# The end of a graph layer's dense part and its expert routing, in three parts of tiles in place of two

### What is the reference?

```python
# y = layernorm(xn + attention @ Wo + bo) * gamma + beta ;  x = x + gcn(xn) + y
# x = x + _L1_ffn_ref(_layernorm(x))
E, G, TOPK_G, K, SCALE, CAP = 64, 8, 4, 8, 2.5, 1024
scores = jax.nn.sigmoid(x2 @ gate_w.T)
s = (scores + gate_b).reshape(T, G, E // G)
group_scores = jax.lax.top_k(s, 2)[0].sum(-1)          # 8 groups of 8 experts
top_groups = jax.lax.top_k(group_scores, TOPK_G)[1]    # 4 groups stay
s = jnp.where(gmask[..., None], s, -jnp.inf).reshape(T, E)
idx = jax.lax.top_k(s, K)[1]                           # 8 experts for each token
w = jnp.take_along_axis(scores, idx, axis=1)
w = w / w.sum(-1, keepdims=True) * SCALE
pos = (jnp.cumsum(oh, axis=0) * oh).sum(-1) - 1        # a token's place at its expert, cut at CAP
h = silu(xb @ w1) * (xb @ w3); yb = h @ w2             # for each expert
```

### What does the change do?

Ten tiles go by three parts (4, 4, 2). TensorE's stream places the turns, gate products and score turns of parts 0 and 1 between the dense products of the last two tiles; VectorE takes `choose(0)` ahead of the eviction of the last `out` tiles and `weigh(0)`, `keep(0)` ahead of the last `gcn` tiles. The four best groups are marked by replacing them (`match_replace`), not by their indices. The running sums of earlier tiles' choices, made on VectorE before, become matmuls with a vector of ones into PSUM, in both layers. The two halves of the block table share their short operations, and its broadcast matmuls use bf16. The last part's gates are split on VectorE. Two products are no longer cut at 500 columns, since a part has at most 500.

```diff
-TB = [(0, 6), (6, NT)]
+TB = [(0, 4), (4, 8), (8, NT)]
 TC = [(c0 // NP, (c0 + cn) // NP) for c0, cn in CH]
-GATE_CH = [[(0, 500), (500, 250)], [(750, 500)]]
...
+    def turned_and_gated(b):
+        for t in range(*TB[b]):
+            pr.add(("turn", 3, t), "act")
+        pr.add(("gate", b), "act")
+
+    for t0, t1 in TB[:2]:
         for t in range(t0, t1):
             pr.add(("out", t), "dve")
         for t in range(t0, t1):
             pr.add(("gcn", t), "dve")
-    for b, (t0, t1) in enumerate(TB):
-        for t in range(t0, t1):
-            pr.add(("turn", 3, t), "act")
-        for c in range(len(GATE_CH[b])):
-            pr.add(("gate", b, c), "act")
-        pr.add(("score", b), "act")
-    for key in (("pos", 0), ("load1",), ("pos", 1), ("table1",)):
+    turned_and_gated(0)
+    pr.add(("out", NT - 2), "dve")
+    pr.add(("score", 0), "act")
+    pr.add(("out", NT - 1), "dve")
+    turned_and_gated(1)
+    pr.add(("pos", 0), "dve")
+    pr.add(("gcn", NT - 2), "dve")
+    pr.add(("score", 1), "act")
+    pr.add(("gcn", NT - 1), "dve")
+    turned_and_gated(2)
+    pr.add(("score", 2), "act")
+    for key in (("pos", 1), ("load1",), ("pos", 2), ("table1",)):
...
-            for b, (t0, t1) in enumerate(TB):
+            for b, (t0, t1) in enumerate(TB[:2]):
...
+            mean_free(XN, yr, 0, u_ready)
+            mean_free(XN, X, 0, xn_ready)
+            mean_free(XN, yr, 1, u_ready)
+            turned_part(0)
+            mean_free(XN, X, 1, xn_ready)
+            gates(0)
+            scores(0)
+            turned_part(1)
+            gates(1)
+            mean_free(XN, yr, 2, u_ready)
+            scores(1)
+            mean_free(XN, X, 2, xn_ready)
+            turned_part(2)
+            gates(2)
+            scores(2)
...
+                V.tensor_copy(m.before16, m.before_m)
+                V.tensor_copy(m.ident16, ident[:, :])
+                link(V.memset(m.ones16, 1.0))
...
-            def add_sum(m, mask, t0, t1):
-
-                e = m.experts
-                link(V.tensor_copy(m.chosen[:, t0 * e:t1 * e], mask))
-                for t in range(t0 + 1, min(t1 + 1, NT)):
-                    link(V.tensor_tensor(m.earlier[:, t * e:(t + 1) * e], m.earlier[:, (t - 1) * e:t * e],
-                                         m.chosen[:, (t - 1) * e:t * e], ALU.add))
-                dve.sem_inc(stage, 1)
...
-                for h in range(-(-m.blocks // 128)):
-                    ex, done, first, past = (m.bcols[:, 4 * h + i:4 * h + i + 1] for i in range(4))
-                    b = lane[:, h:h + 1]
-                    link(V.tensor_scalar(m.junk, now, b, 0.0, ALU.is_le, ALU.add, accum_out=ex))
-                    link(V.scalar_tensor_tensor(out=m.junk, in0=now, scalar=b, in1=m.nblk, op0=ALU.is_le,
-                                                op1=ALU.mult, accum_out=done))
-                    link(V.tensor_tensor(first, b, done, ALU.subtract))
-                    link(V.tensor_scalar(past, ex, float(m.experts), float(64 * SB), ALU.is_ge, ALU.mult))
-                    link(V.scalar_tensor_tensor(out=first, in0=first, scalar=float(SB), in1=past, op0=ALU.mult,
-                                                op1=ALU.add))
-                    link(V.tensor_scalar(ex, ex, float(m.experts - 1), None, ALU.min))
+                halves = -(-m.blocks // 128)
+                ex, done, first, past = (m.bcols[:, 2 * i:2 * i + halves] for i in range(4))
+                b = lane[:, 0:halves]
+                for h in range(halves):
+                    V.tensor_scalar(m.junk, now, b[:, h:h + 1], 0.0, ALU.is_le, ALU.add, accum_out=ex[:, h:h + 1])
+                    link(V.scalar_tensor_tensor(out=then, in0=now, scalar=b[:, h:h + 1], in1=m.nblk, op0=ALU.is_le,
+                                                op1=ALU.mult, accum_out=done[:, h:h + 1]))
+                link(V.tensor_tensor(first, b, done, ALU.subtract))
+                link(V.tensor_scalar(past, ex, float(m.experts), float(64 * SB), ALU.is_ge, ALU.mult))
+                V.scalar_tensor_tensor(out=m.bcols16[:, 2:2 + halves], in0=first, scalar=float(SB), in1=past,
+                                       op0=ALU.mult, op1=ALU.add)
+                link(V.tensor_scalar(m.bcols16[:, 0:halves], ex, float(m.experts - 1), None, ALU.min))
...
+                link(V.memset(by_tile(g8, 8)[:, :, TOPG:], 3e38))
                 for t in range(n):
-                    last = V.max_index(gi[:, 8 * t:8 * t + 8].bitcast(U32), g8[:, 8 * t:8 * t + 8],
-                                       gs[:, 8 * t:8 * t + 8])
+                    last = V.match_replace(gm[:, 8 * t:8 * t + 8], g8[:, 8 * t:8 * t + 8], gs[:, 8 * t:8 * t + 8], -3e38)
                 link(last)
-                link(V.tensor_copy(g8, gi.bitcast(U32)))
-                i8 = iota8[:, :].rearrange("p (a e) -> p a e", a=1).to_broadcast([NP, n, 8])
-                gmv, gsv, g8v = by_tile(gm, 8), by_tile(gs, 8), by_tile(g8, 8)
-                link(V.tensor_tensor(gmv, i8, g8v[:, :, 0:1].to_broadcast([NP, n, 8]), ALU.is_equal))
-                for j in range(1, TOPG):
-                    link(V.tensor_tensor(gsv, i8, g8v[:, :, j:j + 1].to_broadcast([NP, n, 8]), ALU.is_equal))
-                    link(V.tensor_tensor(gmv, gmv, gsv, ALU.add))
-
-                link(V.tensor_scalar(gm, gm, 1e30, -1e30, ALU.mult, ALU.add))
...
+                link(V.tensor_scalar(gm, gm, -2e38, -1e30, ALU.is_gt, ALU.mult))
...
+            def split(b):
+
+                gate = sel_cols(*TB[b])
+                parts = [m1.routes[:, :, TB[b][0]:TB[b][1], i] for i in range(3, 6)]
+                for i in range(3):
+                    link(V.tensor_copy(parts[i], gate))
+                    if i < 2:
+                        link(V.tensor_tensor(gate, gate, parts[i], ALU.subtract))
...
             mixed(*TB[0])
-            passed(*TB[0])
-            joined(*TB[0])
+            finished(*TB[0])
             mixed(*TB[1])
-            passed(*TB[1])
-            joined(*TB[1])
+            finished(*TB[1])
             choose(0)
+            mixed(*TB[2])
             weigh(0)
             keep(0)
+            finished(*TB[2])
             choose(1)
+            weigh(1)
+            keep(1)
+            choose(2)
+            dve.wait_ge(L["iota1"], 16)
 
 
             def last_part():
-                weigh(1)
-                keep(1)
+                weigh(2)
+                keep(2)
+                dve.wait_ge(routes_filled, (NT + 2) * 2)
+                split(2)
 
             block_table(m1, "1", CAP, last_part)
...
-            def ranks(m, key, at, width):
-
-                p = bank(key)[0:NP, 0:width]
-                mm(p, before16, m.chosen[:, at:at + width], start=True, stop=False)
-                mm(p, ones16.to_broadcast([NP, NP]), m.earlier[:, at:at + width], start=False, stop=True
-                   ).then_inc(product_done, 1)
-
-            def load_and_table(m, layer, between=None):
+            def earlier_tiles(p, m, t0, t1, tiles, start, stop):
+
+                last = None
+                for t in tiles:
+                    at = max(t + 1, t0)
+                    last = mm(p[:, (at - t0) * m.experts:(t1 - t0) * m.experts], m.ones16.to_broadcast([NP, NP]),
+                              m.chosen[:, t * m.experts:(t + 1) * m.experts].rearrange("p (a e) -> p a e", a=1)
+                              .to_broadcast([NP, t1 - at, m.experts]), start=start and t == tiles[0],
+                              stop=stop and t == tiles[-1], skip_group_check=True)
+                return last
+
+            def ranks(m, key, t0, t1, there):
+
+                p = bank(key)[0:NP, 0:(t1 - t0) * m.experts]
+                earlier_tiles(p, m, t0, t1, range(t0), True, False)
+                if there:
+                    pe.wait_ge(stage, there)
+                mm(p, m.before16, m.chosen[:, t0 * m.experts:t1 * m.experts], start=(t0 == 0), stop=False,
+                   skip_group_check=True)
+                earlier_tiles(p, m, t0, t1, range(t0, t1 - 1), False, True).then_inc(product_done, 1)
...
-                mm(p, ones16.to_broadcast([NP, 128]), m.chosen[:, (NT - 1) * m.experts:], start=True, stop=False)
-                mm(p, ones16.to_broadcast([NP, 128]), m.earlier[:, (NT - 1) * m.experts:], start=False, stop=True
-                   ).then_inc(product_done, 1)
+                for t in range(NT):
+                    if t == (TB[2][0] if m is m1 else 0):
+                        pe.wait_ge(stage, there)
+                    last = mm(p, m.ones16.to_broadcast([NP, 128]), m.chosen[:, t * m.experts:(t + 1) * m.experts],
+                              start=(t == 0), stop=(t == NT - 1))
+                last.then_inc(product_done, 1)
...
+            for t0, t1 in TB[:2]:
                 for t in range(t0, t1):
-                    last = nc.tensor.transpose(p[0:NP, E1 * (t - t0):E1 * (t - t0 + 1)],
```

(130 more changed lines are left out.)

66 lines of the change are left out of this document (28 added, 38 removed).

### What did one profiled run look like?

How to read it: one execution, slowest core, us unless ns; L and a number is a source line. 1 busy time by engine, 2 the same in 40 slices (tenths; PEclk the granted TensorE clock), 3 DMA queues, 4 the chain that set the end, 5 groups by cost and what they waited for, 6 DMA issues and landing times.

```text
span 1684.9 us, 25487 instructions
## 1 busy us (share of the span) xinstructions
PE 1497.9 (89%) x6301; PEld 780.4 (46%) x6302; DVE 924.0 (55%) x2813; ACT 323.5 (19%) x639; POOL 470.0 (28%) x328
## 2 busy tenths in 40 slices
PE   3888999999996795998999359999999999999993
PEld 1334445845446563545544125555555555555551
DVE  7565433233333565446946856666666666666662
ACT  2231211010001122212112212222222222222220
POOL 0000000000000342002331135555555555555553
PEclk9979999999995797999999669999999999999997
DMA  7000001110005356011043018798888998998776
GB/s 248 1 1 1 1 1 51 51 62 13 0 1 211 108 170 198 28 52 46 1 155 100 25 36 220 192 257 209 226 201 227 264 316 244 294 287 198 199 199 104
DMA packets 141826, 218.79 MB, mean 130 GB/s; under 512 B 11764, under 2 KB 82251, under 8 KB 141420
## 3 DMA queue, kind: packets, MB, share of 16 engines
q1 hardware_dynamic: 113340, 148.67, 27.0%
q0 software_dynamic: 28432, 69.42, 19.0%
HBM read 178.40 MB, written 45.83 MB: 133 GB/s over the span
## 4 chain that ended last, share of the span: by engine, by line
PE 83%; DVE 8%; issue 2%; DMA 2%; DVEq 1%; ACT 1%; POOL 1%; SPq 0%; POOLq 0%; ACTq 0%
PE ps L1866 24%; PE ps L1792 14%; PE ps L1882 12%; PE ps L1719 8%; PE ps L1850 3%; PE ps L2002 3%; PE ps L2080 2%; PE ps L1954 2%; PE ps L1956 2%; PE ps L1874 2%; PE ps L1841 2%; PE ps L1764 1%; PE ps L1750 1%; DMA T<-layer_norm_rows,small 1%; DVE H L1350 1%
## 5 line engine op out<-in xcount | busy, mean ns | idle before, releaser
L1866 PE MATMUL ps<-AT,T 128*128 x872 | 395.5, 596 | 1.0 <-ACT T L801 0.9
L1866 PEld LDWEIGHTS ps<-AT,T 128*128 128x128 f32 x872 | 158.3, 192 | 159.7 <-issue 159.7
L1882 PE MATMUL ps<-AT,T 128*128 x432 | 203.3, 593 | 0.0
L1103 DVE TENSOR_TENSOR T<-W 125x1280 bf16<-125x1280 bf16 x113 | 168.6, 1492 | 0.0
L693 POOL DMA_INDIRECT out<-T,W x54 | 87.0, 1610 | 145.5 <-DVE T L1140 135.5
L693 POOL DMA_INDIRECT layer_norm_rows<-T,W x54 | 85.7, 1587 | 130.6 <-DVE T L1140 123.4
L1349 DVE TENSOR_SCALAR H<-H,X 125x125 f16<-125x125 f16 x207 | 52.5, 253 | 105.0 <-PE ps L2002 97.0
L705 POOL CAST H<-cols 125x80 bf16<-125x80 f32 x1 | 0.3, 321 | 389.6 <-PE ps L1719 389.6
L1792 PE MATMUL ps<-W,T 128*125 128x512 f32 x240 | 105.2, 593 | 2.8 <-DVE T L1545 2.3
L663 POOL DMA_INDIRECT T<-layer_norm_rows,W x56 | 97.5, 1742 | 31.6 <-issue 16.1
L807 ACT ACTIVATE T<-ps 128x256 f32<-128x256 f32 x109 | 41.9, 384 | 335.7 <-PE ps L1866 335.7
(11 more groups left out here) (369 smaller groups left out, 2201.7 us busy)
## 6 DMA issues: line engine op xcount, KB each, us to landing
AT<-in_w SPq DMA_DIRECT2D x192, 512.0 KB, 6.2
W<-in_w1e SPq DMA_DIRECT2D x8, 512.0 KB, 4.7
W<-in_w2e SPq DMA_DIRECT2D x8, 512.0 KB, 6.0
X<-in_x SPq DMA_DIRECT2D x10, 250.0 KB
layer_norm_rows<-XN SPq DMA_DIRECT2D x10, 250.0 KB
layer_norm_rows<-in_zeros_d SPq DMA_DIRECT2D x9, 256.0 KB, 5.8
T<-in_x SPq DMA_DIRECT2D x10, 224.0 KB
XN<-expert_rows SPq DMA_DIRECT2D x10, 224.0 KB
```

The costliest lines, as they stand in the source:

```text
L1103: V.tensor_tensor(m.hot[j], m.iota128.rearrange("p (a s) -> p a s", a=1).to_broadcast([NP, NT, SB]), m.shifted[j].rearrange("p (t a) -> p ...
L1866: last = mm(p, xt_[j][:, k * 128:(k + 1) * 128], weights(e, k * m.width, m.width), start=(m.gated and k == 0), stop=(k == KD - 1))
L1882: last = mm(psum[B_Y[j]][:, :], htb[j][:, c * 128:(c + 1) * 128], weights(e, KD * m.width + c * D, D), start=(c == 0), stop=(c == 1))
```

### What were the times without the change?

| what | value |
|---|---|
| median of 3 runs | 1686.87 us |
| the profiled execution: own time, span | 1686.79 us, 1684.9 us |
| mean granted TensorE clock | 0.942 |
| TensorE busy | 1497.9 us (89%) |
| VectorE busy | 924.0 us (55%) |
| ScalarE busy | 323.5 us (19%) |
| GpSimd busy | 470.0 us (28%) |
| TensorE's share of the chain that ended last | 83% |

### What was predicted before the run?

With TensorE nearly still, one chain through VectorE was taken to set the end of the second layer's routing. 14.5 us there and about 1.5 us in the first layer made 16 us: 1671 us, 1664 to 1679 us in 8 of 10 cases.

### Did it help?

Faster: a run takes 0.77% less time than it did.

| | before | after |
|---|---|---|
| median of 7 runs | 1686.39 us | 1674.69 us |
| lowest to highest | 1685.98 to 1687.16 us | 1665.41 to 1681.33 us |
| profiled execution: own time, span | 1686.79, 1684.9 us | 1673.12, 1671.3 us |
| mean granted TensorE clock | 0.942 | 0.944 |
| TensorE, VectorE busy | 1497.9, 924.0 us | 1497.5, 931.7 us |

The ratio after to before is 0.9923, with a 95% interval of 0.9898 to 0.9948: 13 us less, between 9 and 17. The predicted 1671 us lies 4 us from the median, inside the predicted range. What was added up to get there did not hold in its largest term.

A forecast was written before the change was run, and what follows sets the result against it.

The forecast's parts named there:

- up to the second layer's table: Second layer, last dense product to table: part 0's choosing, weighing and keeping move under the last four products; 9 us won.
- from the table to the loop: Second layer, table to block loop: shared short operations take 1.5 us off, the split on VectorE should be 4 us shorter.
- in the first layer: First layer's routing: it loses its nine small additions, about 1.5 us.
- The step that failed: Second layer's table start: near 952 us in the trace against 961.51 us before, 9 us won.
- first product to end of last: Second layer's dense products: with turning and gating of eight tiles ahead of it, the last gcn product ends near 931 us.
- last tiles' norm: Second layer, after the last gcn product: 6 us for the norm of the last tiles.
- choose(1), weigh(1), keep(1): Second layer, after the last tiles' norm: 10 us for these steps, beside which TensorE gates the last two tiles.
- choose(2), to the table: Second layer, just ahead of the table: 4 us for choosing for the last two tiles.
- The way to end slower: Second layer's last products and gates take twice as long at TensorE's low clock: 1691 us; slower by over 0.2%: 0.04.

### Why was the prediction right in its total and wrong in its parts?

The prediction was 16 us less, 1671 us. It counted 9 us won up to the second layer's table, 5.5 us from the table to the loop, and 1.5 us in the first layer. Measured were 11.7 us less at the median, 1674.69 us, in the range of 1664 to 1679 us. By the traces only 2.4 us were won up to the second layer's table (at a like clock), 4.4 us behind it and 2.6 us in the first layer: 9.4 us. The profiled executions are 13.6 us apart in span; what they show beyond these steps lies in stretches that the change does not touch, and that this brought the total so near is luck.

**The main cause of the gain is fewer and shorter steps on VectorE's routing chain in both layers, not the interleaving of gates with the dense products.** With the sums of earlier tiles on TensorE and the shorter table alone, the kernel took 1678.0 us against 1685.76 us. With the choice by replacement and the split on VectorE added, but two parts and all gates behind the last product, it took 1671.01 us, where the whole change took 1674.12 us in the same rounds. From the first dense product to the loop that kernel needs 122.5 us, the changed one 123.0 us, and the kernel before 128.3 or 129.8 us. Step by step in the traces of the kernels with two parts, sums and table brought 2.6 us in the first layer, 2.6 us up to the second layer's table (at a like clock) and 0.9 us behind it, the replacement 2.2 us and the split on VectorE 1.6 us: 9.9 us, against 9.4 us for the whole change.

**The step that failed: the table would start about 101 us after the first dense product instead of 110.5 us.** The changed kernel's table starts after 109.7 us. The terms, predicted (they add up to 100 us) and measured in its trace:

| term | predicted | measured |
|---|---|---|
| first product to end of last | 80 us | 85.3 us (842.60 to 927.88) |
| last tiles' norm | 6 us | 7.9 us (to 935.75) |
| choose(1), weigh(1), keep(1) | 10 us | 11.6 us (to 947.39) |
| choose(2), to the table | 4 us | 4.9 us (to 952.33) |

The first term is the largest miss. On TensorE the gates of eight tiles, moved ahead of the last product, cost two times about 6.3 us (turning 1.9, a wait of 0.9 for ScalarE's eviction, the product 3.5), the score turns and place matmuls between the products another 1.5 us, and the slow start at the low clock 1.6 us, shown by the two traces of before. So the last product ended 85.3 us after the first, 15 us later than in the kernel with two parts (70.5 us).

Even so it was not the last product that held the chain, as the prediction had it, but VectorE. With part 0's choosing, weighing and keeping and the norm between them it was free for the last two tiles only 85.7 us after the first product (928.29 us), and it evicted the last product 2.8 us after its end. From its first choice at 910.46 us to the table at 952.33 us VectorE waited for others for 3.7 of 41.9 us. Part 0's choice was indeed hidden under the products; the same time came back behind them, in a later start on the last tiles and in a third norm and choice, whose many short operations took 4.9 us for two tiles against 6.8 us for four.

A second reason is where the work was put. `weigh(0)` ran beside GpSimd's multiplication by gamma, and two of its operations took 1.19 and 1.45 us in place of 0.18 and 0.44 us, which they took in a kernel that weighed later, away from GpSimd's work. Two additions in the last tiles' norm took 1.54 and 1.27 us beside GpSimd's split of part 0's gates, in place of 0.69 us with GpSimd idle: that is 1.4 of the 1.9 us by which the norm exceeded its term. The Trainium skill, "SBUF — State Buffer", section "Who interferes with whom", says that a VectorE operation with two SBUF inputs contends with a GpSimd operation that reads SBUF. For the longer operation of `weigh` and for the additions, which have two inputs in SBUF, the traces agree, with the times just given. The shorter one, with four columns, has one such input and a constant; its 1.19 against 0.18 us stands as measured here.

In that kernel, with `weigh(0)` and `keep(0)` behind the last norm, the norm ended 3.5 us sooner and the table started only 1.0 us sooner. VectorE then waited for the last product, which ended 85.0 us after the first, and had the moved work still to do. So VectorE's own work is what mostly fills this stretch, and the last product's end lies just behind it as a second bound.

**From the table to the loop** 5.5 us were predicted (1.5 for shared operations, 4 for the split on VectorE) and 4.4 us measured, 17.7 to 13.3 us, by other means. No duration stood behind the 4 us. The three steps can be told apart: the sums and the table alone took 0.9 us off (17.7 to 16.8 us), the split on VectorE 1.6 us in the kernel with a last part of four tiles (to 15.2 us), and the last part of two tiles in place of four 1.9 us (to 13.3 us), as its weighing, keeping and splitting follow the table. With two tiles the split on VectorE is worth only 0.6 us: put back on GpSimd alone, this stretch took 13.9 us.

**In the first layer** 1.5 us were predicted for the nine additions. The traces show 1.4 us up to the table and 1.2 us more from there to the loop, in every kernel that had the sums and the shorter table: 2.6 us. The prediction left the first layer's table out; its broadcast matmuls alone went from 1.03 to 0.39 us with bf16.

**That the total came near has a second source.** The segments that the change touches are 9.4 us shorter where the clock at the first dense product was alike, and 7.8 us against the first trace of before. The medians are 11.7 us apart. In both traces of the changed kernel TensorE's clock came back to 2.4 GHz 15 us after the first layer's loop began, in those of before after 20 us, and that loop took 100.7 and 100.8 us against 103.6 and 102.9 us. The stretch from there to the second layer's dense products took 194.5 and 194.3 us against 196.4 and 196.8 us, also with an earlier return of the clock. Four other kernels with the same first-layer code had it back in the loop after 20 us (two) and 23 us (two), and one of them needed 196.7 us for the next stretch, so the change does not fix it. Whether the shorter gaps make the early return more frequent is open: it would need many traces of each kernel. In the later rounds, with 20 times of the kernel before and 7 of the changed one, the means were 1683.9 and 1674.2 us: 9.7 us apart, close to the 9.4 us of the traces.

**The way to end slower did not come about.** The prediction named a clock that falls among the last products and doubles them. It stayed at 0.99 from 900 to 932 us and fell once they were done, 4 us after the last. Only the gates of the last two tiles met the low clock: their product took 3.56 us for 250 columns, where those before it took 3.54 us for 500, and VectorE waited 1.5 us for the place matmuls behind them, inside the 11.6 us above. Later the changed kernel spends 50 us at 1.2 GHz, against spells of 10 and 47 us before, and its loop to the end takes the same 705.7 us.

### What carries over to other kernels?

Before work is moved ahead of a producer's last item to hide it, add its length to that item's end, and add up what the consuming engine has to do until it is free for that item. Here the last product ended 85.3 us after the first, and VectorE was free for the last tiles at 85.7 us. Work that is only moved on the engine that bounds the tail comes back behind it; what is taken off that engine mostly stays off. A further part repeats every fixed step of the tail, so compare the plan with the same short cuts on the old schedule; here those alone gave the whole gain. Size what follows the last dependency (here weighing, keeping and splitting the last part) as small as the parts allow, and keep it away from operations of an engine that delays it.

### What did the runs show of the hardware?

A four-column operation of VectorE took 1.19 us beside GpSimd's work and 0.18 us without it, one of 256 columns 1.45 us in place of 0.44 us, and one of 512 columns 1.54 us in place of 0.69 us, so here the smallest was delayed most in proportion. Kernels that differ in nothing ahead of the first layer's loop saw TensorE's clock return 15.4, 19.6 or 23.1 us after its first matmul, and that loop took 100.7 us with the earliest return and 104.4 us with the latest. The kernel before, within 1.2 us in its first 7 runs, spread over 10 us (1677.47 to 1687.46) in 20 further ones. Its fastest had a mean granted clock of 0.948, its slowest 0.942.
